# Six gathered embedding tables instead of four, with the rows of a bag added up by the DMA and no gathers in the head

### What does this kernel compute?

```python
def forward(dense_x, tables, indices, bot, top):     # dense_x 2048x13, indices 26x2048x20
    x = mlp(dense_x, bot, sigmoid_last=False)        # 13 -> 512 -> 256 -> 64
    pooled = vmap(lambda tab, ix: take(tab, ix, axis=0).sum(axis=1))(tables, indices)
    Tcat = concatenate([x[:, None, :], transpose(pooled, (1, 0, 2))], axis=1)   # 2048 x 27 x 64
    Z = einsum('bim,bjm->bij', Tcat, Tcat)
    li, lj = tril_indices(27, k=-1)
    R = concatenate([x, Z[:, li, lj]], axis=1)       # 415 features
    return mlp(R, top, sigmoid_last=True)            # 415 -> 512 -> 256 -> 1
```

### What was edited?

Six tables are gathered (12 bags) and 20 are counted. No gather runs ahead of period 0; the last gather of bag n is due in period 2 + 17 * n // 11 (2, 3, 5, 6, 8, 9, 11, 12, 14, 15, 17, 19), all of them paced. A bag's rows land in 4 sums: the first 4 gathers write, gathers 4 to 19 are DMAs that add to what stands there, each after the gather 4 before it has landed. VectorE sums 4 rows instead of 20. The indices of the first two tables have a load of their own, those of the gathered rows are loaded after table 1. GpSimd zeroes one array of 512 columns, which two DMAs repeat over slots and newest; the dense vector is copied from feats to slots in period 0. The first high and low part of table 0, and the absolute values of its first chunk, move ahead in their engines' order.

```diff
-GATHERED = 4
+GATHERED = 6
-HEAD_BAGS = 2
+SUMS = 4
+FIRST_BAG = 2
 PACE = 2
 def bag_period(C, bags, n):
-    if n < HEAD_BAGS:
-        return n + 1
-    return HEAD_BAGS + (C - HEAD_BAGS - 1) * (n - HEAD_BAGS + 1) // (bags - HEAD_BAGS)
+    return FIRST_BAG + (C - 1 - FIRST_BAG) * n // (bags - 1)
...
-        rows = sb(ctx, "rows", [P, RING, L, D])
+        rows = sb(ctx, "rows", [P, RING, SUMS, D])
...
             def _(sp):
-                sp.dma_start(idx[:, :], count_idx).then_inc(idx_in, 16)
-                sp.dma_start(look[:, :, :], look_idx).then_inc(look_in, 16)
+                sp.dma_start(idx[:, 0:EARLY_TABLES * PG], first_idx).then_inc(first_idx_in, 16)
                 for q in range(NP):
                     load_chunk(0, q)
+                    if q == 0:
+                        sp.dma_start(idx[:, EARLY_TABLES * PG:], count_idx).then_inc(idx_in, 16)
...
                 for q in range(NP):
                     load_chunk(1, q)
+                sp.dma_start(look[:, :, :], look_idx).then_inc(look_in, 16)
+                sp.wait_ge(zeros_made, 1)
+                for whole in (slots[:, :, :].rearrange("p s k -> p (s k)"),
+                              newest[:, :, :, :, :].rearrange("p h s k i -> p (h s k i)")):
+                    parts_of = whole.rearrange("p (a x) -> p a x", x=BANK)
+                    sp.dma_start(parts_of, zeros[:, :].rearrange("p (a x) -> p a x", a=1).to_broadcast(
+                        [P, parts_of.shape[1], BANK])).then_inc(slots_zeroed, 16)
...
                 def gather_bag(n):
+                    first = PERIOD_OF[n - 1] if n > 0 else 0
+                    periods = PERIOD_OF[n] - first
                     if n >= RING:
                         pool.wait_ge(bag_summed, n - RING + 1)
                         pool.sem_inc(pool_waited, 1)
                     for l in range(L):
-                        if n >= HEAD_BAGS and l % PACE == 0:
-                            first, periods = PERIOD_OF[n - 1], PERIOD_OF[n] - PERIOD_OF[n - 1]
+                        landed = gathered[n % RING][l % SUMS]
+                        if l % PACE == 0:
                             pool.wait_ge(unpacked, UNITS * (first + 1) + UNITS * periods * l // L + 1)
                             pool.sem_inc(pool_waited, 1)
+                        if l >= SUMS:
+                            pool.wait_ge(landed, 16 * (L // SUMS * (n // RING) + l // SUMS))
+                            pool.sem_inc(pool_waited, 1)
                         nc.gpsimd.indirect_dma_start(
-                            rows[:, n % RING, l, :], None, tables[n // TILES],
+                            rows[:, n % RING, l % SUMS, :], None, tables[n // TILES],
                             bass.IndirectOffsetOnAxis(ap=look[:, n, l:l + 1].bitcast(U32), axis=0),
-                            compute_op=ALU.bypass).then_inc(gathered[n % RING], 16)
+                            compute_op=ALU.bypass if l < SUMS else ALU.add).then_inc(landed, 16)
...
-                nc.gpsimd.memset(slots[:, :, :], 0.0).then_inc(slots_zeroed, 1)
-                nc.gpsimd.memset(newest[:, :, :, :, :], 0.0).then_inc(slots_zeroed, 1)
+                nc.gpsimd.memset(zeros[:, :], 0.0).then_inc(zeros_made, 1)
...
                     else:
-                        act.wait_ge(slots_zeroed, 2)
-                        for h in range(TILES):
-                            nc.scalar.activation(slots[h * D:(h + 1) * D, :, 0],
-                                                 bot_banks[i % 2][0:D, h * P:(h + 1) * P], ACT.Relu, bias=bb2[:, :])
                         nc.scalar.activation(feats[0:D, 0, :], bot_banks[i % 2][0:D, 0:B], ACT.Relu,
                                              bias=bb2[:, :]).then_inc(bot_act, 1)
+                def slot_dense():
+                    act.wait_ge(slots_zeroed, 32)
+                    act.wait_ge(bot_act, len(bot_steps))
+                    for h in range(TILES):
+                        last = nc.scalar.copy(slots[h * D:(h + 1) * D, :, 0], feats[0:D, 0, h * P:(h + 1) * P])
+                    last.then_inc(dense_kept, 1)
+
+                sum_abs(0, 0)
                 for u in range(UNITS):
                     unpack_unit(0, u)
-                    if u < NP:
-                        sum_abs(0, u)
+                    if u % 2 == 0 and u // 2 + 1 < NP:
+                        sum_abs(0, u // 2 + 1)
...
                 def sum_bag(n):
-                    dve.wait_ge(gathered[n % RING], 16 * L * (n // RING + 1))
+                    for a in range(SUMS):
+                        dve.wait_ge(gathered[n % RING][a], 16 * (L // SUMS) * (n // RING + 1))
...
                 make_scale(0)
+                if 0 not in HI_ON_ACT:
+                    make_hi(0, 0)
+                make_lo(0, 0)
                 for d in range(FIRST_PAIRS):
                     onehot_pair(1, d)
-                dve.wait_ge(slots_zeroed, 2)
-                for q in range(HI_BEFORE):
+                for q in range(1, HI_BEFORE):
```

More of the change, by code:

```diff
@@ L105, in build_program @@
     RING = 2
+    EARLY_TABLES = 2
+    assert L % SUMS == 0
     PAIRED = SLOTS - 1
@@ L125, in build_program @@
     dense_t = inp("dense_t", [NBOT[0], B])
-    count_idx = inp("count_idx", [P, C * PG], I32)
+    first_idx = inp("first_idx", [P, EARLY_TABLES * PG], I32)
+    count_idx = inp("count_idx", [P, (C - EARLY_TABLES) * PG], I32)
     look_idx = inp("look_idx", [P, BAGS, L], I32)
@@ L154, in build_program @@
         look_in = sem("look_in")
+        first_idx_in = sem("first_idx_in")
         idx_in = sem("idx_in")
@@ L158, in build_program @@
         consts_ready = sem("consts_ready")
+        zeros_made = sem("zeros_made")
         slots_zeroed = sem("slots_zeroed")
+        dense_kept = sem("dense_kept")
         bot_mm = sem("bot_mm")
@@ L183, in build_program @@
         pool_waited = sem("pool_waited")
-        gathered = [sem(f"gathered{i}") for i in range(RING)]
+        gathered = [[sem(f"gathered{i}_{a}") for a in range(SUMS)] for i in range(RING)]
         bag_summed = sem("bag_summed")
@@ L206, in build_program @@
         bt2 = sb(ctx, "bt2", [1, 1])
+        zeros = sb(ctx, "zeros", [P, BANK])
         slots = sb(ctx, "slots", [P, P, QUAD])
         newest = sb(ctx, "newest", [P, TILES, P, 2, STAGE])
-        rows = sb(ctx, "rows", [P, RING, L, D])
+        rows = sb(ctx, "rows", [P, RING, SUMS, D])
         bags = sb(ctx, "bags", [P, RING, D])
@@ L514, in grams @@
                         pe.wait_ge(slots_set, stage + 1)
+                        if stage == 0:
+                            pe.wait_ge(dense_kept, 1)
                         if stage > 0 or half > 0:
@@ L729, in _ @@
                             sum_abs(1, NP - 1)
+                        if t == 0 and u == UNITS - 1:
+                            slot_dense()
                         if t + 2 < C and u in abs_slot:
@@ L759, in _ @@
                 IDX_STEPS = 8
-                EARLY_TABLES = 2
                 def place_lookups(part_no, tables):
@@ L767, in place_lookups @@
                     row, p, j, f0, f1 = idx[:, own], idx_p[:, own], idx_j[:, own], idx_f[:, 0, own], idx_f[:, 1, own]
-                    dve.wait_ge(idx_in, 16)
+                    dve.wait_ge(idx_in if part_no else first_idx_in, 16)
                     ts(j, row, P.bit_length() - 1, None, ALU.logical_shift_right).then_inc(idx_step, 1)
@@ L863, in pool_bags @@
                 def pool_bags(t):
+                    if t == 0:
+                        dve.wait_ge(slots_zeroed, 32)
                     dve.wait_ge(lo_taken, t + 1)
@@ L1002 @@
         in_maps.append({**shared, "dense_t": np.ascontiguousarray(dense[own].T),
-                        "look_idx": np.ascontiguousarray(bags), "count_idx": lanes.reshape(P, C * PG)})
+                        "look_idx": np.ascontiguousarray(bags),
+                        "first_idx": np.ascontiguousarray(lanes[:, :, 0:2].reshape(P, 2 * PG)),
+                        "count_idx": np.ascontiguousarray(lanes[:, :, 2:].reshape(P, (C - 2) * PG))})
     r = run_bass_kernel_spmd(nc, in_maps, core_ids=list(range(CORES)))
```

### What did one profiled run look like?

The page is one execution under the profiler, slowest core; times in us unless marked ns, Lnnn a source line. Parts: engine busy times, 40 slices in busy tenths (PEclk is TensorE's granted clock), DMA queues, the critical chain, the costliest instruction groups (busy, mean ns, idle before and its releaser), DMA issues.

```text
span 556.1 us, 11779 instructions; the slowest of 8 cores (511.2 to 556.1 us)
## 1 busy us (share of the span) xinstructions
PE 428.7 (77%) x4604; PEld 328.0 (59%) x4604; DVE 467.0 (84%) x672; ACT 410.3 (74%) x611; POOL 227.2 (41%) x176
## 2 busy tenths in 40 slices
PE   0401067969699978897799969899879898889897
PEld 0200044746488756785587746687658676557795
DVE  6510067999999999999999999999999999999623
ACT  0701068976689996899899996899998899786035
POOL 8777200003445452435734543654444442444000
PEclk9999997998799998999899998899999999899999
DMA  8921006445355455455465455455455445424000
GB/s 231 318 56 28 12 17 217 134 166 174 118 201 160 159 167 174 145 191 176 131 191 178 143 180 176 143 179 177 144 179 181 161 153 181 153 90 166 21 1 0
DMA packets 19566, 80.23 MB, mean 144 GB/s; under 512 B 4893, under 2 KB 5163, under 8 KB 19384
## 3 DMA queue, kind: packets, MB, share of 16 engines
q1 hardware_dynamic: 14392, 74.23, 40.0%
q0 software_dynamic: 5120, 5.25, 4.2%
HBM read 79.46 MB, written 0.00 MB: 143 GB/s over the span
## 4 chain that ended last, share of the span: by engine, by line
DVE 43%; issue 24%; PE 20%; another core or an unknown queue 7%; ACT 6%; DVEq 0%; ACTq 0%
DVE parts L858 11%; PE ps L484 11%; DVE parts L849 9%; DVE onehot_p L811 8%; DVE onehot_c L819 8%; ACT absolute L641 3%; PE ps L470 3%; DVE newest L870 3%; ACT counts L632 1%; PE ps L543 1%; PE ps L523 1%; DVE feats L365 1%; PE ps L497 1%; PE ps L566 1%
## 5 line engine op out<-in xcount | busy, mean ns | idle before, releaser
L421 POOL DMA_INDIRECT rows<-table,look x160 | 218.6, 1366 | 284.9 <-ACT counts L632 252.9
L632 ACT CAST counts<-ps 128x990 int32<-128x990 f32 (+1 forms) x198 | 220.1, 1136 | 103.3 <-PE ps L470 51.5
L484 PE MATMUL ps<-counts,parts 128*128 128x256 fp8e3 x2156 | 292.6, 285 | 0.0
L484 PEld LDWEIGHTS ps<-counts,parts 128*128 128x128 f16 x2156 | 200.4, 99 | 53.4 <-issue 0.2
L470 PE MATMUL ps<-onehot_c,onehot_p 60*128 60x99 bf16 x1892 | 82.8, 215 | 74.5 <-issue 39.2
L470 PEld LDWEIGHTS ps<-onehot_c,onehot_p 60*128 60x128 bf16 x1892 | 51.7, 98 | 110.8 <-issue 63.0
L811 DVE TENSOR_TENSOR onehot_p<-iota_by_lane,place 128x1280 bf16<-128x1280 bf16 (+1 forms) x110 | 81.3, 739 | 4.0 <-remote 3.3
L858 DVE SCALAR_TENSOR_TENSOR parts<-raw_last,coef,parts 128x1792 f16<-128x1792 f32 (+1 forms) x44 | 81.2, 1848 | 0.4
L858 DVE SCALAR_TENSOR_TENSOR parts<-raw_first,coef,parts 128x1792 f16<-128x1792 f32 (+1 forms) x44 | 81.2, 1845 | 0.4
L641 ACT ACTIVATE absolute<-raw_first 128x1792 bf16<-128x1792 f32 (+1 forms) x44 | 66.7, 1515 | 0.7 <-ACT absolute L641 0.4
L641 ACT ACTIVATE absolute<-raw_last 128x1792 bf16<-128x1792 f32 (+1 forms) x44 | 66.6, 1514 | 0.6 <-issue 0.2
(11 more groups left out here) (59 smaller groups left out, 194.3 us busy)
## 6 DMA issues: line engine op xcount, KB each, us to landing
raw_first<-counted SPq DMA_DIRECT2D x33, 896.0 KB
raw_last<-counted SPq DMA_DIRECT2D x33, 896.0 KB
raw_first<-counted SPq DMA_DIRECT2D x11, 448.0 KB
raw_last<-counted SPq DMA_DIRECT2D x11, 448.0 KB
rows<-table,look POOLq DMA_INDIRECT x160
wt<-w_top SPq DMA_DIRECT2D x1, 1792.0 KB
wb<-w_bot SPq DMA_DIRECT2D x1, 512.0 KB
wt<-w_top SPq DMA_DIRECT2D x1, 512.0 KB
```

The source lines that it names most:

```text
L421: nc.gpsimd.indirect_dma_start(rows[:, n % RING, l, :], None, tables[n // TILES], bass.IndirectOffsetOnAxis(ap=look[:, n, l:l + 1].bitcast ...
L484: mm = nc.tensor.matmul(acc[t % 2][:, 0:B], parts[:, j, :], count_bytes[t % 2][:, j % COLS, 0:B, j // COLS], start=(j == 0), stop=(j == SP ...
L632: nc.scalar.copy(counts[t % 2][:, :, u * UG * GS:(u * UG + g) * GS].rearrange("p c (g h s) -> p h g c s", h=HALVES, s=HS), unit_ps[n % 2][ ...
```

### How fast was the old version?

| | us |
|---|---|
| median of 3 runs | 557.05 (557.04 to 557.29) |
| the profiled execution | 557.73, span of its slowest core (core 1) 556.1 |
| median span, die 0 / die 1 | 554.3 / 512.7 |
| granted TensorE clock, die 0 / die 1 (share of full) | 0.963 / 0.952 |
| busy in the span: VectorE (DVE) | 467.0 (84%) |
| TensorE (PE) | 428.7 (77%) |
| ScalarE (ACT) | 410.3 (74%) |
| GpSimd (POOL) | 227.2 (41%) |

### What was expected?

GpSimd was taken to set the pace: VectorE's 513 - 39.5 - 12.6 = 461 us, 458 with GpSimd's lighter start, plus about 60 us of waits for bags, gives 518 us, range 472 to 558.

### What happened to the run time?

The kernel now needs 8.2% more time.

The changed kernel takes 602.24 us (601.92 to 603.63, 4 runs) against 557.04 us: ratio 1.0817, 95% interval 1.0798 to 1.0835. It is slower by 45 us. The profiled execution took 602.14 us, with a span of 600.6 us on core 4. The dies, which ended 42 us apart before, now end together at 598 us.

What follows compares the result with a forecast made beforehand.

Steps and rivals of the forecast that it cites:

- Two counted tables and the lighter reduces save 52 us of VectorE: On VectorE's path between head and tail: two tables fewer save 39.5 us, reduces of 4 rows instead of 20 save 12.6 us.
- The freeze of one die in the head goes with the gathers there: In the head, 30 to 55 us: without unpaced gathers the freeze goes (three in four), both dies end near 513 us.
- GpSimd, not VectorE, sets the pace, and VectorE waits for the bags: Over the paced gathers: VectorE waits 10 to 16 us for each of 5 or 6 pairs of bags, about 60 us.
- the time of one gather: On GpSimd: 1.8 to 2.0 us beside a working VectorE, 1.25 us with its gap while VectorE waits.
- The price of a writing gather: On GpSimd: 0.94 us at least, 1.25 us with the gap; 2.0 us each beside a working VectorE.
- The way in which the time was said to end slower: Die 0's freeze has another cause and stays, with bag waits at full size: 569 us; slower had chance 0.15.

### Why the kernel became slower, and where the prediction went wrong

The main cause is the time that GpSimd needs to issue 240 gathers of which 192 add. From the first to the last they take 41.0 to 560.6 us, 2.17 us each, and GpSimd hardly rests in between. VectorE, which set the pace before, waits 141 us for the rows of the bags. Let every gather write instead of add, with all waits and the schedule kept, and one core of die 0 takes 535.1 instead of 599.3 us, and VectorE waits 77.5 instead of 141.0 us there. The time of the chip, which die 1 sets in that kernel, falls from 602 to 560 us.

Point by point:

- **Two counted tables and the lighter reduces save 52 us of VectorE: right.** Its busy time fell from 467.3 to 411.6 us, by 55.7 us, and a reduce of 4 rows, estimated at 0.5 us, took 0.59 us.
- **The freeze of one die in the head goes with the gathers there: right.** In the kernel before with nothing changed but the gathers' places in the schedule, none of them in the head, the time was 521.15 us and both dies ended at 517 us, 4 us over the 513 us that were taken for them; on the same chip they had been 39 us apart. How the gathers stop TensorE and ScalarE of one die was not tried: the same gathers leave the other die alone (from 30 to 55 us TensorE works 1.8 us on each core of one die and 18.4 to 19.3 us on those of the other), and it is one die on one chip and the other on another.
- **GpSimd, not VectorE, sets the pace, and VectorE waits for the bags: right as a mechanism, too small by more than half in size.** The waits were put at 60 us and measured 141 us. This is the step that failed, and it turned a forecast gain of 39 us into a loss of 45.
- **The term mis-sized is the time of one gather.** It was put at 1.8 to 2.0 us beside a working VectorE and at 1.25 us beside an idle one, both from gathers that write. A gather that adds takes 1.55 + 0.30 = 1.85 us beside an idle VectorE, and 2.50 us beside a working one (fifteen intervals from 135.68 to 173.25 us). By these, 59.2 us, the three periods that two bags have, hold 24 of their 40 gathers, and the other 16 take 16 x 1.85 = 30 us of waiting. Five such pairs of bags give an estimate of 150 us, near the 141 measured and a little high, as a fifth of the gathers write. The change from writing to adding stood in the diff, and its price on the issuing engine was taken for zero.
- **The price of a writing gather was right, and the sum made of it low.** With every gather writing, the interval beside a working VectorE was 2.04 us on average on core 2, and beside an idle one 1.25 us, and VectorE still waited 77.5 us, 17 more than forecast. The forecast's own terms, 10 to 16 us for each of 5 or 6 pairs of bags, span 50 to 96 us. Even 96 would not have reached 141.
- **The way in which the time was said to end slower (569 us, from a freeze that stays) was not the one.** The freeze went, and the time was 602 us all the same.

Whether it is the adding or the number of tables can be read from four kernels, median span of the cores of die 0. Three have the changed kernel's head; the one with 4 tables and writing has the old head, less its gathers:

| | rows written side by side | rows added by the DMA |
|---|---|---|
| 4 gathered tables | 517 us | 511 us |
| 6 gathered tables | 533 us | 598 us |

With 4 tables the adding does no harm, since GpSimd has room: VectorE works 286 us in a stretch of 300 us. That kernel, with all else of the change, took 516.63 us, 7% less than the kernel before. With 6 tables the adding costs 65 us. And with 6 tables even plain gathers are 16 us slower than with 4: VectorE works 35 us less and waits 50 us more for bags.

That the adds are slow because each waits for the landing of an earlier one is excluded. In the changed kernel GpSimd waited 11.2 us for landings in all, and 47 gathers with their gaps of 0.30 us fill a stretch of 100 us. With written rows the waits cost nothing either: with 20 rows side by side, where no gather waits for another, the core of die 0 took 536.3 us, as against 535.1 us with the waits.

Two things make a gather long, and the trace of the changed kernel holds both. The first is its kind: at the least 0.94 us to write and 1.55 us to add (1.00 and 1.55 us in the same idle stretch of VectorE), with 32 and 144 packets. The Trainium skill, page "DMA: Bandwidth & Descriptors", section "SWDGE vs HWDGE vs iDMA", says that a DMA which accumulates can be issued from GpSimd alone, and that a GpSimd core computes each descriptor pair in software. The packets and the issue time, which rise together here, agree with that. The second is VectorE: adding gathers take about 0.65 us longer, 2.50 against 1.85 us from one to the next, while it works. The Trainium skill, page "SBUF — State Buffer", section "SBUF: two separate sides", says that GpSimd can't write its descriptors while VectorE runs an operation that holds the port pair they share. The trace agrees in that adding gathers take 1.55 us, their least, when VectorE waits; which of VectorE's operations holds them was not tried.

TensorE's granted clock fell from 0.952 on the die that did not freeze before to 0.865. VectorE's busy time and its waits for bags account for the 85 us of difference to that die, so the clock is taken as a companion of the idle stretches; it was not tried by itself.

### What carries over to other kernels?

Before work is moved to an engine with room, price one instruction of exactly the new kind on it, beside a busy neighbour and beside an idle one: an indirect DMA that adds was 0.6 us dearer for GpSimd than one that writes, and 240 of them filled 519 us. An engine at 41% busy has little room if its instructions stretch by a third or more beside the engine it is to relieve. When a change has several parts, look at them apart: here taking the gathers out of the head was worth 36 us, and six tables hid it.

### What was not expected of the hardware?

- An indirect DMA of 128 rows of 256 bytes that adds takes GpSimd 1.55 us to issue beside an idle VectorE, and 144 packets; one that writes takes 0.94 us and 32 packets.
- The landing of such a gather (2.3 us at the least, 3.2 us the median) is hidden when four sums take turns: GpSimd waited 11.2 us for it over 240 gathers.
- Forty gathers issued without a pause in the head went with a stop of TensorE and ScalarE, and mostly of VectorE, of about 40 us on one die alone. Paced by the work of period 0 and later, 160 gathers did nothing of the kind, and the kernel before took 521.15 instead of 557.42 us.
